# Relational graph layers: the first 96 edge tiles summed by counts on TensorE instead of by row gathers

## The edit

In both relational layers the first 96 tiles leave the gather loop, which then has 43 rounds. They are done in seven batches (four of 12 tiles with windows of 3 nodes, three of 16 tiles with windows of 2 nodes), each batch spread over five rounds, that is 20 supertile slots of the remaining loop. In slots 0 to 10 VectorE builds for each tile a weighted one-hot of the low seven bits of the source and a one-hot of (source block, relation, node); TensorE multiplies the two into counts by source row in two pieces (of 294 columns each, or 196), and ScalarE copies them to SBUF. In slots 11 to 17 TensorE multiplies the 49 blocks of node rows held in SBUF with the counts of the batch (144 or 128 columns). Slot 18 applies the relation matrices, and in slot 19 VectorE adds the batch to `ACC`, one operation a tile. The ordinary product has one PSUM bank in place of two and waits for the sums of one supertile later. The second layer's table is also kept in `ACC[:, 0]`, the first node pair is taken 17th, and table stages begin at loop round 20 of 43. The tests by which the kernel picks between its fast loop and a general path for other graphs now also look at the windows of the head tiles; the general path isn't taken here.

```diff
+HEAD_BODIES = 6
+HEAD_TILES = HEAD_BODIES * BODY_TILES
+PHASES = ((3, 12, 4, HEAD_TILES // 2), (2, 16, 3, 0))
+BATCH_ROUNDS = 5
+BATCH_SLOTS = BATCH_ROUNDS * BODY
+BUILD_SLOTS = 11
+SUM_SLOTS = 7
+HEAD_COLS = max(batch * R * width for width, batch, _, _ in PHASES)
+P_HEAD = 256
+SWAP = 16
...
+ROUNDS = FAST_BODIES - HEAD_BODIES
+FIRST_STAGE = LAG - HEAD_BODIES
+HI = NODE_STS
+IOTAS = HI * R * PHASES[0][0]
...
-        WORK = sb("WORK", [P, 2, ST_TILES, R * WINDOW])
+        ARENA = sb("ARENA", [P, 7 * 1024])
+        WORK = ARENA[:, 0:4096].rearrange("p (s v c) -> p s v c", s=2, v=ST_TILES)
+        HLO = sb("HLO", [P, 2, P])
+        HOT_KEY = sb("HOT_KEY", [P, 2, IOTAS])
...
-        B_UP, B_TR, B_TAB = 2, 3, 4
-        B_ROOT, B_FIN = 6, 6
-        B_PROD = (5, 7)
+        B_UP, B_TR, B_TAB = 2, 3, 2
+        B_ROOT, B_FIN = 3, 6
+        B_PROD = 5
+        B_PIECE = (4, 6)
+        B_HEAD = 7
...
+        def rgcn_loop(e, nb, body, stages, after, head=None, first=None):
...
+            with e.If(nb < GEN_BODIES):
+                if first is not None:
+                    first(True)
+                begin, tiles, batches = 0, 0, 0
+                for width, batch, count, tile in PHASES:
+                    with e.Fori(0, count) as m:
+                        for rr in range(BATCH_ROUNDS):
+                            i = m * BATCH_ROUNDS + (begin + rr)
+                            at = body(i, True)
+                            for s in range(BODY):
+                                at(s)
+                                if head is not None:
+                                    head(rr * BODY + s, width, batch, m * batch + tiles, m * batch + tile,
+                                         m + batches, i * BODY + s)
+                                if begin >= FIRST_STAGE:
+                                    stages(s, i - FIRST_STAGE, i - (FIRST_STAGE - 1), i)
+                    begin += count * BATCH_ROUNDS
+                    tiles += count * batch
+                    batches += count
+                for i in range(begin, FIRST_STAGE + SWAP + 1):
+                    q = i - FIRST_STAGE
+                    slots(i, True, (q, q + 1 if q < SWAP else 0, i))
+                with e.Fori(FIRST_STAGE + SWAP + 1, ROUNDS) as i:
+                    slots(i, True, (i - FIRST_STAGE, i - FIRST_STAGE, i))
+                after(ROUNDS, True)
+                with e.Fori(ROUNDS - FIRST_STAGE, PAIRS) as q:
+                    for s in range(BODY):
+                        stages(s, q, q)
+                settle(e)
...
-                with pool.Fori(0, nb) as i:
+                with pool.Fori(0, nb if n == 2 else rounds) as i:
...
+            head = slice(0, HEAD_TILES)
+            link(nc.vector.tensor_copy(HINT[:, :], V[:, SRC, head]))
+            link(nc.vector.tensor_single_scalar(HINT[:, :], HINT[:, :], P.bit_length() - 1, ALU.arith_shift_right))
+            nc.vector.tensor_tensor(HREL[:, :], V[:, DST, head], T0B[:, head], ALU.subtract)
+            link(nc.vector.tensor_copy(HHIGH[:, :], HINT[:, :]))
+            nc.vector.scalar_tensor_tensor(HLOW[:, :], HHIGH[:, :], -float(P), V[:, SRC, head], ALU.mult, ALU.add)
+            link(nc.vector.scalar_tensor_tensor(HKEY[:, :], HHIGH[:, :], float(R), V[:, TYP, head], ALU.mult, ALU.add))
+            for width, batch, turns, tile in PHASES:
+                part = slice(tile, tile + batch * turns)
+                nc.vector.scalar_tensor_tensor(HKEY[:, part], HKEY[:, part], float(width), HREL[:, part],
+                                               ALU.mult, ALU.add)
...
-                    v.load(offs, T0I[0:1, ds(k * ST_TILES, ST_TILES)])
+                    v.load(offs, T0I[0:1, ds(k * ST_TILES + HEAD_TILES, ST_TILES)])
                     for j in range(ST_TILES):
                         if j:
                             v.wait_ge(a_step[n], k * (ST_TILES - 1) + j)
                         acc = ACC[:, n, ds(window_at(j), TWIN)]
-                        nc.vector.tensor_tensor(acc, acc, PS[:, B_PROD[bank], j * TWIN:(j + 1) * TWIN], ALU.add
+                        nc.vector.tensor_tensor(acc, acc, PS[:, B_PROD, j * TWIN:(j + 1) * TWIN], ALU.add
...
+                def head(slot, width, batch, done, tile, m, k):
+                    if slot < BUILD_SLOTS:
+                        for a in range(slot, batch, BUILD_SLOTS):
+                            at = a // BUILD_SLOTS + slot * (batch // BUILD_SLOTS) + min(slot, batch % BUILD_SLOTS)
+                            t = ds(tile + at, 1)
+                            v.wait_ge(h_pc[n], (done + at) * 2 + 2)
+                            nc.vector.tensor_scalar(HLO[:, ds((done + at) % 2, 1), :].rearrange("p o f -> p (o f)"),
+                                                    IOTA[:, 0:P], HLOW[:, t], V[:, EW, t], ALU.is_equal, ALU.mult)
+                            nc.vector.tensor_scalar(
+                                HOT_KEY[:, ds((done + at) % 2, 1), 0:HI * R * width].rearrange("p o f -> p (o f)"),
+                                IOTA[:, 0:HI * R * width], HKEY[:, t], 1.0, ALU.is_equal, ALU.mult
+                            ).then_inc(h_oh[n], 1)
+                    if slot == BATCH_SLOTS - 1:
+                        v.wait_ge(h_pr[n], m + 1)
+                        v.wait_ge(add_done[n], k + 3)
+                        for a in range(batch):
+                            if a % ST_TILES == 0:
+                                v.load(offs, T0I[0:1, ds(tile + (2 * ST_TILES + a), ST_TILES)])
+                            acc = ACC[:, n, ds(window_at(a % ST_TILES), width)]
+                            v.wait_ge(h_add[n], done + a)
+                            nc.vector.tensor_tensor(acc, acc, PS[:, B_HEAD, P_HEAD + a * width:P_HEAD + (a + 1) * width],
+                                                    ALU.add).then_inc(h_add[n], 1)
+                        v.wait_ge(h_add[n], done + batch)
...
+
+            def table_1_stages(s, q, b, i=None):
                 if s == 0:
-                    sums_added(0, i)
-                    act.wait_ge(r_mm[1], b + 1)
+                    pair_sums_added(0, q, i)
+                    act.wait_ge(r_mm[1], q + 1)
                     nc.scalar.activation(H[:, :], ACC[:, 0, pair_cols(b)], ACT.Relu).then_inc(ht_ready[1], 1)
                 if s == 1:
-                    table_copy(1, b)
-
-            def table_2_stages(s, b, i=None):
+                    act.wait_ge(t_mm[1], q + 1)
+                    settle(act)
+                    nc.scalar.activation(ACC[:, 0, pair_cols(b)], PS[:, B_UP, 0:PAIR_COLS], ACT.Copy
+                                         ).then_inc(t_ev[1], 1)
...
+                def head(slot, width, batch, done, tile, m, k):
+                    cols = HI * R * width // 2
+                    slab = ARENA[:, 0:batch * 2 * cols].rearrange("p (a c) -> p a c", a=batch)
+                    if slot < BUILD_SLOTS:
+                        if slot == 0:
+                            act.wait_ge(h_sum[n], m + 1)
+                        for a in range(slot, batch, BUILD_SLOTS):
+                            at = a // BUILD_SLOTS + slot * (batch // BUILD_SLOTS) + min(slot, batch % BUILD_SLOTS)
+                            for half in range(2):
+                                act.wait_ge(h_pc[n], (done + at) * 2 + (half + 5))
+                                nc.scalar.activation(slab[:, at, half * cols:(half + 1) * cols],
+                                                     PS[:, B_PIECE[half], 0:cols], ACT.Copy).then_inc(h_ev[n], 1)
+                    if slot == BUILD_SLOTS + SUM_SLOTS:
+                        act.wait_ge(h_sum[n], m + 2)
+                        nc.scalar.activation(HSUM[:, 0:batch * R * width], PS[:, B_HEAD, 0:batch * R * width], ACT.Copy
+                                             ).then_inc(h_sc[n], 1)
...
             def product(n, k, slot, fast):
 
                 pe.wait_ge(ss_ev[n], k + 2)
-                pe.wait_ge(add_done[n], k + 2)
+                pe.wait_ge(add_done[n], k + 3)
...
+                def head(slot, width, batch, done, tile, m, k):
+                    half_cols = HI * R * width // 2
+                    group = R * width
+                    slab = ARENA[:, 0:batch * 2 * half_cols].rearrange("p (a c) -> p a c", a=batch)
+                    if slot < BUILD_SLOTS:
+                        for a in range(slot, batch, BUILD_SLOTS):
+                            at = a // BUILD_SLOTS + slot * (batch // BUILD_SLOTS) + min(slot, batch % BUILD_SLOTS)
+                            pe.wait_ge(h_oh[n], done + (at + 1))
+                            ring = ds((done + at) % 2, 1)
+                            for half in range(2):
+                                pe.wait_ge(h_ev[n], (done + at) * 2 + (half + 1))
+                                nc.tensor.matmul(PS[:, B_PIECE[half], 0:half_cols],
+                                                 HLO[:, ring, :].rearrange("p o f -> p (o f)"),
```

(159 more changed lines are left out.)

118 lines of the change are left out of this document (74 added, 44 removed).

## The computation

```python
h = relu(layernorm(x))
# relational layer, twice: 4 relations, one weight per edge
m = sum_r mask(edge_type == r) * (h[src] @ W[r])
h = segment_sum(m * ew, dst) + h @ root + bias      # relu after the first
x = x + h
# convolution, on relu(layernorm(x)): y0, y1 are linear in the node rows
w = relu(edge_attr @ W_fc1) @ W_fc2                  # per edge
out = segment_sum(products(w, y[src], sh), dst)      # then a linear map, added to x
# dst is min(6250 * u**2, ...) of uniform u, sorted: the low nodes have the most edges
```

## The kernel as it stood

| what | value |
|---|---|
| time, median of 3 | 3064.19 us |
| profiled execution, its own time | 3065.26 us |
| profiled execution, span | 3063.4 us |
| TensorE matmul (PE) busy | 2264.9 us, 74% |
| VectorE (DVE) busy | 1603.5 us, 52% |
| ScalarE (ACT) busy | 806.3 us, 26% |
| GpSimd (POOL) busy | 2246.0 us, 73% |
| granted TensorE clock, mean | 0.816 |

### Profiler output for the unedited kernel

The page is one execution under the profiler, slowest core; times in us unless marked ns, Lnnn a source line. Parts: engine busy times, 40 slices in busy tenths (PEclk is TensorE's granted clock), DMA queues, the critical chain, the costliest instruction groups (busy, mean ns, idle before and its releaser), DMA issues.

```text
span 3063.4 us, 51607 instructions
## 1 busy us (share of the span) xinstructions
PE 2264.9 (74%) x12074; PEld 1844.8 (60%) x12074; DVE 1603.5 (52%) x5614; ACT 806.3 (26%) x2266; POOL 2246.0 (73%) x2374
## 2 busy tenths in 40 slices
PE   3667666776776666776666676659888888999997
PEld 2555555555555455655556666656666666767766
DVE  6433333333443333333345555537777777777776
ACT  4111111111111111111112222224444444444443
POOL 3777777777777677777777777757777777777775
PEclk9877777777778777777787777768999999998998
DMA  8311111122222111111112222212221122112113
GB/s 223 97 52 52 53 52 53 56 57 59 59 59 60 50 52 52 52 52 52 53 54 59 59 58 59 59 41 58 56 56 57 56 57 57 56 57 57 56 57 84
DMA packets 118480, 187.67 MB, mean 61 GB/s; under 512 B 42282, under 2 KB 76152, under 8 KB 118378
## 3 DMA queue, kind: packets, MB, share of 16 engines
q0 software_dynamic: 76176, 157.97, 18.3%
q1 hardware_dynamic: 42282, 29.47, 3.3%
HBM read 174.11 MB, written 17.26 MB: 62 GB/s over the span
## 4 chain that ended last, share of the span: by engine, by line
POOL 38%; issue 30%; PE 16%; DMA 8%; DVE 3%; ACT 3%; DVEq 1%; POOLq 1%; ACTq 1%; SPq 0%
POOL GT L518 38%; DMA GT<-table_h,STAGE 5%; PE PS L1231 5%; PE PS L1154 3%; PE PS L1138 3%; DMA GT<-table_y,STAGE 2%; PE PS L1197 1%; PE PS L1202 1%; DVE ACC L754 1%; PE PS L1119 1%; ACT STAGE L970 1%; DVEq L749 0%; DVE WORK L859 0%; PE PS L1124 0%; PE PS L1085 0%
## 5 line engine op out<-in xcount | busy, mean ns | idle before, releaser
L518 POOL DMA_INDIRECT GT<-table_h,STAGE x1568 | 1486.1, 948 | 513.2 <-issue 467.8
L1154 PE MATMUL PS<-OH,GT 128*128 128x128 f32 x3136 | 809.9, 371 | 465.5 <-DMA GT<-table_h,STAGE 440.8
L1154 PEld LDWEIGHTS PS<-OH,GT 128*128 128x128 f32 x3136 | 601.2, 249 | 637.0 <-DMA GT<-table_h,STAGE 448.2
L518 POOL DMA_INDIRECT GT<-table_y,STAGE x784 | 739.9, 944 | 249.8 <-issue 229.8
L754 DVE TENSOR_TENSOR ACC<-ACC,PS 128x32 f32 x1584 | 299.1, 189 | 945.9 <-PE PS L1138 752.4
L1001 ACT ACTIVATE SS<-PS 128x512 f32<-128x512 f32 x392 | 234.1, 597 | 1592.4 <-PE PS L1154 1590.4
L1138 PE MATMUL PS<-SS,WREL 128*128 128x128 f32 x3152 | 602.8, 355 | 4.4 <-ACT SS L1001 4.3
L1138 PEld LDWEIGHTS PS<-SS,WREL 128*128 128x128 f32 x3152 | 562.5, 267 | 7.9 <-ACT SS L1001 7.6
L1231 PE MATMUL PS<-OH,WORK 128*128 128x128 f32 x3136 | 444.7, 301 | 99.7 <-DVE WORK L862 99.7
L1231 PEld LDWEIGHTS PS<-OH,WORK 128*128 128x128 f32 x3136 | 410.8, 211 | 126.9 <-DVE WORK L862 126.1
L803 DVE TENSOR_SCALAR OH<-IOTA,V 128x128 f32<-128x128 f32 x1568 | 444.1, 358 | 48.8 <-issue 45.2
(11 more groups left out here) (112 smaller groups left out, 881.7 us busy)
## 6 DMA issues: line engine op xcount, KB each, us to landing
GT<-table_h,STAGE POOLq DMA_INDIRECT x1568, 2.5
GT<-table_y,STAGE POOLq DMA_INDIRECT x784, 2.4
basis_t<-in_basis SPq DMA_DIRECT2D x1, 4000.0 KB
EA<-basis_t SPq DMA_DIRECT2D x200, 20.0 KB
table_h<-TB SPq DMA_DIRECT2D x25, 128.0 KB, 1.9
table_y<-TB SPq DMA_DIRECT2D x25, 128.0 KB, 2.0
out_x<-X SPq DMA_DIRECT2D x1, 2944.0 KB
X<-in_x SPq DMA_DIRECT2D x3, 768.0 KB, 12.5
```

The lines of the kernel that those rows point to most:

```text
L518: pool.indirect_dma_start(out=GT[:, s * ST_TILES + j, :], out_offset=None, in_=table, in_offset=IDX(ap=STAGE[:, s, j:j + 1], axis=0)).then ...
L1154: last = nc.tensor.matmul(PS[:, B_OUT + s % 2, j * P:(j + 1) * P], rows, OH[:, s % 2, j, :], start=True, stop=True)
```

## Timing with the edit

Change in run time: -6.2%.

| what | before | after |
|---|---|---|
| time, median | 3064.03 us (4 runs) | 2874.27 us (4 runs, 2872.7 to 2877.64) |
| ratio to before, 95% interval | 1 | 0.9382 (0.9366 to 0.9399) |
| span of the profiled execution | 3063.4 us | 2871.0 us |
| granted TensorE clock, mean | 0.816 | 0.907 |

The account below looks back on a forecast made before the run. GpSimd's gathers were taken to bound the relational layers: 3064 us less 241 us for 192 gathers gives 2823 us, plus about 3 us preparation and 6 us held-up gathers gives 2832 us, range 2815 to 2910 us.

Parts of the forecast that it names:

- the pacing engine: Relational layers: GpSimd issues 320 gathers in 400 us at 1.253 us each; 192 fewer take off 241 us.
- the convolution would keep its length: After the relational layers: the convolution was to last as long as before, adding nothing to the change in time.
- TensorE's room: Relational layers, per 100 us batch: 69 us old plus 30 us added TensorE work, no room at a clock of 0.74.
- the fuller stretches run at the higher clock: Relational layers beside batches: TensorE's clock was expected to rise from 0.74 to one like the convolution's 0.95.
- The estimate of 85 us busy in a batch: Relational layers: TensorE's old and added work together, shrunk by the higher clock, some 85 us per 100 us batch.
- the clock low: Relational layers: TensorE pacing at its lower clock throughout, 141 us a batch, gives 3394 us; chance of any slower result 0.04.
- 9 us for preparation and held-up gathers: Whole kernel: about 3 us of preparation plus about 6 us where TensorE holds the gathers up in places.
- VectorE's added work by busy time: Relational layers: VectorE gains about 1 us a tile, 12 to 16 us on its 38 us per stretch.
- the 15 us of gathers ahead: Relational layers: gathers run up to three supertiles, 15 us, ahead, which was to cover the uneven slots.
- the hand-overs as unchanged: Between layers: the hand-over was to keep its length, adding nothing to the change in time.

## Review

### Why the prediction was right in the main and short by 42 us

**What made the kernel faster.** GpSimd's gathers, one indirect DMA a tile, set the pace of both relational layers, at 1.25 us each. The change takes 192 of them away, worth 240 us, and the time fell from 3064.03 to 2874.27 us. With the same loops and nothing done for those tiles the kernel took 2849.2 us against 3068.06 us, while the mean TensorE clock fell back from 0.907 to 0.830. So the gain comes from the gathers and not from the faster clock. The prediction had GpSimd as the pacing engine of these layers, and this step held, as did the one that the convolution would keep its length (999.7 and 999.9 us).

**TensorE's room.** The prediction said that the added products fit only if the fuller stretches run at the higher clock, and that they would. They did: in 400 us of the first layer the mean granted clock rose from 0.74 to 0.93, between the two levels of 1.2 and 2.4 GHz and near the upper, and TensorE's busy time rose from 276.5 to only 304.6 us with half as many records again. The estimate of 85 us busy in a batch, a stretch of 100 us, was too high; the trace has 76. With 42 of the 49 sum products of a batch left out, the kernel took 2878.04 us, no less than the 2878 us that the changed kernel's ratio gives on that chip. No run holds the clock low with the added work in place, so what that would have cost isn't shown.

**The step that failed: 9 us for preparation and held-up gathers.** The forecast was 2832 us and the result 2874.3 us, inside the range of 2815 to 2910 us. The forecast gain was 232 us, the measured one 190 us. Against the 9 us that the sum allowed, the stretches of the two traces give back some 48 us: 24 us in layer two, 17 us in the passage from there to the convolution, 6 us in layer one, and nothing for preparation, as the first gather starts at 50.1 us instead of 50.3 us. Two costs were mis-sized or not seen.

- *VectorE at the end of a batch.* The prediction counted VectorE's added work by busy time, 12 to 16 us in a stretch of 100 us, and let the 15 us of gathers ahead absorb uneven slots. The busy time was about right, 11 us in the first layer. But the 16 window additions at the end of a batch wait for each other: 16 x 0.16 us of work take 6.2 us, and at the turn of the longer loop VectorE pauses for 3 us more. TensorE then waits 9 us for its next one-hots. In layer one, and in layer two as long as no table stages run, the traces show no stall of GpSimd over 1 us behind a batch end, so the gathers ahead do cover it. Where the second layer's table is built beside it, the engines catch up too slowly, ScalarE stages the next indices late, and GpSimd stops. With only one window of a batch added and the others left out, that wait of TensorE was 3.0 us, GpSimd's idle time above 0.30 us a gather in layer two fell from 25.4 to 8.3 us, and the kernel took 2855.58 us, about 23 us less than the 2878 us of the changed kernel on that chip, though TensorE was busier (235.5 us instead of 221.5 us in 303 us around the last three batches). The wait named in the profile, ScalarE's staging, is only the end of that chain.
- *The clearing of the sums.* The prediction took the hand-overs as unchanged. That held from layer one to layer two (15.1 and 15.6 us), but the passage from layer two to the convolution grew from 31.4 to 48.6 us. GpSimd clears two buffers right after its last gather, 5.66 and 5.02 us. Before the change VectorE had only additions from PSUM in that time; now a statistics operation of 0.17 us fell into it and took 10.93 us. With the clearing held back until VectorE had made its last one-hots, the passage was 38.1 us and the kernel took 2865.27 us, about 13 us less than those 2878 us. The Trainium skill, "SBUF — State Buffer", section "SBUF: two separate sides", describes a pair of ports that GpSimd and some operations of VectorE take as an exclusive lock, so that the later one waits for the whole instruction. The traces agree in that the delayed operation ended within 0.1 us of the second memset. Its record starts 0.30 us before that of the first memset, so the records don't show which of the two asked first.

The rest of layer two's loss appears also without any work for the 96 tiles: GpSimd's idle time above 0.30 us a gather is 8.9 us there and 3.7 us in the kernel before, some 5 us more. It stands beside gaps of about 3 us that VectorE has at each of the ten turns of the five-round loops (2.95 to 3.54 us in the changed kernel) and never at those of the one-round loop. The Trainium skill, "Runtime: NRT & Kernel Launch", section "Instruction fetch mechanics", says that a taken branch to code outside what is held must wait for its fetch. The trace fits, with 107 packets on an instruction queue where there were 15, but no run here took the gap away, so its cause is argued and not shown. That the other 6.7 us of the longer passage are a backlog of the engines is likewise read from the traces alone. So is the share of layer one, which gains nothing from either remedy: two stalls at its start, of 4.23 and 4.97 us instead of 3.02 and 1.12 us, and 4.55 and 2.03 us without the work for the 96 tiles.

### What to carry to other kernels

When work is taken from the engine that sets the pace, count what is added on the others by the length of its longest serial piece, not by busy time alone: a chain of 16 dependent additions with 2.6 us of work made a hole of 6.2 us. Look also at what starts when the pacing engine is done, since a GpSimd memset that met nothing before can stop VectorE once the timing shifts. In this kernel TensorE, once fuller and at a higher clock, took on half as many matmul records again for a tenth more busy time.

### What the runs showed of the hardware beyond what was expected

- During two GpSimd memsets, of 5.66 and 5.02 us, VectorE's `tensor_scalar` operations on SBUF stood still: 10.93 us for 0.17 us of work in the changed kernel, 11.90 us for 1.11 us without the work for the 96 tiles. `tensor_tensor` additions with a PSUM operand went on in 0.19 us in the kernel before; one that stood behind held-up one-hots, in the kernel with one added window, is recorded with 10.99 us and ended together with them. The indirect gathers of GpSimd did nothing of the kind to the one-hots: 355 ns a one-hot before, 359 ns after, beside gathers of 949 and 951 ns.
- A dependent addition of two or three columns costs VectorE 0.16 us of work and about 0.16 us of wait for the one before it; where four window offsets are loaded in between, the wait is 0.53 to 0.88 us.
- A one-hot of 588 columns took 0.54 us and one of 128 columns 0.36 us, so 4.6 times the columns cost 1.5 times the time.
